# A mixture-of-experts stage split in two parts, with the last batch's gating between its tiles

**Profile.** One profiled execution on the slowest core, in us unless ns is written; L12 is line 12 of the kernel. 1 busy time (PEld: TensorE's weight loads), 2 busy tenths in 40 slices (PEclk: granted clock), 3 DMA queues, 4 the chain that ended last, 5 costly groups with the idle time before them and its releaser, 6 DMA issues.

```text
span 876.2 us, 19644 instructions
## 1 busy us (share of the span) xinstructions
PE 693.4 (79%) x5544; PEld 358.9 (41%) x5545; DVE 629.8 (72%) x1482; ACT 447.6 (51%) x695; POOL 312.0 (36%) x512
## 2 busy tenths in 40 slices
PE   5859999989988887988898989887502999998900
PEld 2343333333343332334333334322402988888800
DVE  6969788888978886798987898950560655555636
ACT  1340556775555564646555646557101666666604
POOL 3871132223112183131255321337033444444441
PEclk9985699999979898889989998979655999999955
DMA  9783435011001020110111110001011222221173
GB/s 319 242 292 115 140 107 183 16 45 44 19 27 38 9 79 20 43 45 1 45 53 33 54 45 1 2 14 36 4 44 53 62 60 63 61 57 55 40 192 96
DMA packets 58990, 62.45 MB, mean 71 GB/s; under 512 B 8338, under 2 KB 44696, under 8 KB 58784
## 3 DMA queue, kind: packets, MB, share of 16 engines
q1 hardware_dynamic: 54560, 52.93, 20.0%
q0 software_dynamic: 4352, 8.53, 3.0%
HBM read 34.67 MB, written 26.90 MB: 70 GB/s over the span
## 4 chain that ended last, share of the span: by engine, by line
PE 43%; DVE 28%; issue 12%; DVEq 7%; ACT 3%; DMA 2%; POOL 2%; SPq 0%; another core or an unknown queue 0%; ACTq 0%; POOLq 0%
PE banks L650 14%; DVE mx L988 12%; PE banks L607 9%; PE banks L632 6%; PE banks L602 3%; DVEq L1120 3%; PE banks L659 2%; DVE region L1125 2%; POOL pairs L1246 2%; DVEq L1130 2%; ACT region L770 2%; DVE region L1132 2%; PE banks L725 1%; DVE w_sb L856 1%; PE banks L713 1%
## 5 line engine op out<-in xcount | busy, mean ns | idle before, releaser
L988 DVE TENSOR_REDUCE mx<-banks 128x1 f32<-128x512 f32 (+3 forms) x640 | 365.2, 629 | 57.3 <-PE banks L607 49.5
L770 ACT ACTIVATE region<-banks 128x1024 f32<-128x1024 f32 (+3 forms) x256 | 200.9, 838 | 150.1 <-PE banks L632 147.7
L607 PE MATMUL banks<-region 64*128 64x512 bf16 (+3 forms) x768 | 202.0, 361 | 13.6 <-DVE mx L988 12.5
L632 PE MATMUL banks<-region 64*128 64x512 bf16 (+3 forms) x768 | 135.3, 349 | 16.2 <-ACT region L770 10.4
L650 PE MATMUL banks<-region 128*32 128x512 f32 (+3 forms) x1024 | 125.0, 563 | 1.7 <-POOL region L1255 1.6
L770 ACT ACTIVATE cs_sb<-banks 128x1024 f32<-128x1024 f32 (+2 forms) x128 | 90.3, 760 | 61.5 <-PE banks L632 61.0
L602 PE MATMUL banks<-mask_sb,half_sb 64*128 64x128 bf16 (+1 forms) x384 | 87.7, 255 | 36.1 <-DVE mx L988 25.2
L1266 POOL DMA_INDIRECT results<-region,dest x72 | 70.7, 982 | 96.9 <-DVE region L1138 91.4
L1125 DVE TENSOR_TENSOR region<-banks,b_sb 128x512 f32<-128x512 f32 x72 | 49.8, 691 | 73.2 <-PE banks L725 57.1
L1255 POOL TENSOR_SCALAR_AFFINE_SELECT region<-region 128x256 f32<-128x256 f32 x160 | 64.3, 408 | 99.2 <-ACT region L770 97.2
L632 PEld LDWEIGHTS banks<-region 64*128 64x128 bf16 x768 | 39.8, 96 | 126.7 <-issue 56.8
(11 more groups left out here) (152 smaller groups left out, 744.9 us busy)
## 6 DMA issues: line engine op xcount, KB each, us to landing
region<-stack SPq DMA_DIRECT2D x128, 112.0 KB
stack<-x_sb SPq DMA_DIRECT2D x16, 384.0 KB, 3.4
region<-pairs SPq DMA_DIRECT2D x72, 66.0 KB
stack<-x_sb SPq DMA_DIRECT2D x16, 256.0 KB, 3.8
xT_sb<-in_xT SPq DMA_DIRECT2D x4, 512.0 KB, 12.1
stack<-fill SPq DMA_DIRECT2D x2, 1024.0 KB, 10.5
stack<-x_sb SPq DMA_DIRECT2D x16, 128.0 KB, 2.8
w_sb<-in_w SPq DMA_DIRECT2D x1, 2048.0 KB, 10.4
```

The source lines that it names most:

```text
L607: last = mm(ring[:, bank, m * n:(m + 1) * n], qst[rows, v % NG, slot_, sb_ * P:(sb_ + 1) * P], kst[rows, v % NG, slot_, t0:t0 + n], start= ...
L632: last = mm(score[:, slot_, par, 0:n], kst[rows, u % NG, slot_, j * P:(j + 1) * P], qst[rows, u % NG, slot_, s0:s0 + n], start=True, stop= ...
L770: nc.scalar.activation(probs[i % 6][:, :, 0:n], score[:, i % 2, :, 0:n], ACT.Exp, scale=SCALE).then_inc(exp_done, 1)
L988: read(v.tensor_reduce(dst, src, AX.X, ALU.max, negate=True))
```

**Timings so far.**

| | us |
|---|---|
| median of 3 runs | 869.42 (865.66 to 870.08) |
| the profiled execution | 878.01, span 876.2 |
| TensorE busy | 693.4 (79% of the span) |
| VectorE busy | 629.8 (72%) |
| ScalarE busy | 447.6 (51%) |
| GpSimd busy | 312.0 (36%) |

**Reference program.**

```python
x = _layernorm(x + attention(x, W_Q, W_K, W_V, W_O))   # rotary Q and K, causal softmax

gate_probs = softmax(x @ Wg + bg)                      # 8 experts
_, top_idx = top_k(gate_probs, 2)
selected = gate_probs * one_hot(top_idx).sum(-2)
selected = selected / (selected.sum(-1, keepdims=True) + 1e-08)
h = gelu(einsum('bsf,efh->bseh', x, W1) + b1)          # W1: 8 x 128 x 512
y = einsum('bseh,ehf->bsef', h, W2) + b2               # W2: 8 x 512 x 128
x = _layernorm(x + einsum('bsef,bse->bsf', y, selected))
```

**Change tried.**

- The expert stage is planned in two parts. 40 tiles hold rows of the first three batches only; VectorE plans them during the last attention unit (event "TA"). The 32 tiles after them hold the rest and are planned from "TB" events once the last batch is ranked.
- The last batch's chain, its 16 scatters and the "TB" events run between the first 26 tiles, at most two chain events or two scatters to a tile.
- The results of the first three batches are read back while the last tiles run, and their sums and statistics run between tiles 62 and 70; only the last batch's follow the last tile.
- W1 is no longer kept in SBUF. A tile's W1, first bias and second bias (644 values in each of 128 rows) come by DMA, with its pairs, into one of 8 buffers; a load waits until the result of the tile 8 before it is out.
- ScalarE reads the first product from PSUM and adds the first bias inside gelu, in four instructions of 128 columns in place of one of 512; TensorE waits for each quarter. The weight copy on ScalarE, the first bias on VectorE and the cast of the destination rows are gone.

```diff
+EARLY = (2 * (B - 1) * BT - (E - 1)) // TL * TL
+LATE = NTILE - EARLY
+
+OLD = -(-(2 * (B - 1) * BT + E - 1) // TL) * TL
...
+            if u == NU - 1 and k == 4:
+                ev.append(("TA",))
     last = NU * NB - 1
     ev += [("PV", last), ("EV", 2 * NU - 1), ("OT", 2 * NU - 1)]
-    for _, events in sorted(after(B - 1).items()):
-        ev += events
+    ev.append(("END",))
+    for i, (_, events) in enumerate(sorted(after(B - 1).items())):
+        ev += [("TILE", i)] + events
...
+def tile_events():
+
+    groups = []
+    for e, r in EVENTS[END + 1:]:
+        if e[0] == "TILE":
+            groups.append([])
+        else:
+            groups[-1].append((e, r))
+    chain = [g for g in groups if g[0][0][0] != "SC"]
+    plan = {}
+    for i, g in enumerate(chain):
+        plan.setdefault(2 * i // 3, []).extend(g)
+    first = 2 * (len(chain) - 1) // 3 + 1
+    scatters = [e for g in groups if g[0][0][0] == "SC" for e in g]
+    for i, e in enumerate(scatters):
+        plan.setdefault(first + i // 2, []).append(e)
+    for i in range(4):
+        plan.setdefault(first + i, []).append((("TB", i), None))
+    done = max(plan)
+    assert done < EARLY - TL + 2
+
+    at = OLD + 6
+    for b in range(B - 1):
+        plan.setdefault(at + 3 * b, []).append((("ADD", b), None))
+        plan.setdefault(at + 3 * b + 1, []).append((("SUM", b, 0), None))
+        plan.setdefault(at + 3 * b + 2, []).append((("SUM", b, 1), None))
+    return plan
+
+
+TILE_EVENTS = tile_events()
...
+            def load_pairs(turn, k):
+                t = sp.value_load(tile_at[0:1, bass.ds(turn * TL + k, 1)], min_val=0, max_val=E * CAPT + SPARE - 1)
+                e = sp.value_load(expert[0:1, bass.ds(turn * TL + k, 1)], min_val=0, max_val=E - 1)
+                if not (isinstance(turn, int) and turn == 0):
+
+                    sp.wait_ge(result_out[k], turn * 16)
+                sp.dma_start(w1e[:, k, :], w1[bass.ds(e, 1)].rearrange("o p n -> p (o n)")).then_inc(pair_in[k], 16)
+                sp.dma_start(xg[:, k, :], pairs.rearrange("(t p) n -> t p n", p=P)[bass.ds(t, 1)]
+                             .rearrange("o p n -> p (o n)")).then_inc(pair_in[k], 16)
+
+            def load_back(b):
+                for k in range(2):
+                    sp.dma_start(back[b][:, k, :, :], results[k * B * S + b * S:k * B * S + (b + 1) * S, :]
+                                 .rearrange("(t p) n -> p t n", p=P)).then_inc(back_in[b], 16)
+
+
+            sp.wait_ge(tiles_ready, 1)
+            sp.wait_ge(pv_done, NB * (NU - 1))
+            for k in range(TL):
+                load_pairs(0, k)
+            with sp.Fori(1, EARLY // TL - 1) as turn:
+                for k in range(TL):
+                    load_pairs(turn, k)
+
             sp.wait_ge(pad_ready, 1)
             for e_ in range(E):
                 row = sp.value_load(pad_row[0:1, e_:e_ + 1], min_val=0, max_val=(E * CAPT - 1) * P)
                 sp.dma_start(pairs[bass.ds(row, P), :], pad[:, :]).then_inc(spare_in, 16)
-
-
-            sp.wait_ge(tiles_ready, 1)
+            for k in range(TL):
+                load_pairs(EARLY // TL - 1, k)
+
+            sp.wait_ge(tiles_ready, 2)
             sp.wait_ge(spare_in, 16 * (1 + E))
             sp.wait_ge(pairs_out, 16 * 2 * NT)
-
-            def load_pairs(turn, k):
-                t = sp.value_load(tile_at[0:1, bass.ds(turn * TL + k, 1)], min_val=0, max_val=E * CAPT + SPARE - 1)
-                if not isinstance(turn, int):
-
-                    sp.wait_ge(ys_ready, turn * TL + (k + 1 - TL))
-                sp.dma_start(xg[:, k, :], pairs.rearrange("(t p) n -> t p n", p=P)[bass.ds(t, 1)]
-                             .rearrange("o p n -> p (o n)")).then_inc(pair_in[k], 16)
-
-            for k in range(TL):
-                load_pairs(0, k)
-            with sp.Fori(1, NTILE // TL) as turn:
+            with sp.Fori(EARLY // TL, NTILE // TL - 1) as turn:
                 for k in range(TL):
                     load_pairs(turn, k)
+            for k in range(TL):
+                load_pairs(NTILE // TL - 1, k)
+                if k == 1:
+                    for i in range(TL):
+                        sp.wait_ge(result_out[i], 16 * (OLD // TL))
+                if k in (1, 3, 5):
+                    load_back(k // 2)
...
             for k in range(TL):
                 sp.wait_ge(result_out[k], 16 * (NTILE // TL))
-            for b in range(B):
-                for k in range(2):
-                    sp.dma_start(back[b][:, k, :, :], results[k * B * S + b * S:k * B * S + (b + 1) * S, :]
-                                 .rearrange("(t p) n -> p t n", p=P)).then_inc(back_in[b], 16)
+            load_back(B - 1)
...
             def stage_down(turn, k):
+                if first_late(turn, k):
+                    pe.wait_ge(tiles_ready, 2)
                 e = pe.value_load(expert[0:1, bass.ds(turn * TL + k, 1)], min_val=0, max_val=E - 1)
-                pe.wait_ge(gelu_done, turn * TL + (k + 1))
                 if not first_use(turn, k):
                     pe.wait_ge(y_read, turn * TL + (k - 1))
                 for hc in range(HC):
-                    last = mm(banks[:, 6 + k % 2, 0:D], hg[:, k % 2, hc * P:(hc + 1) * P],
+                    pe.wait_ge(gelu_done, turn * (TL * HC) + (k * HC + hc + 1))
+                    last = mm(down[k % 2], hg[:, k % 2, hc * P:(hc + 1) * P],
                               w2_sb[:, bass.ds(e, 1), hc, :].rearrange("p a n -> p (a n)"),
                               start=(hc == 0), stop=(hc == HC - 1))
                 last.then_inc(y_done, 1)
             def stage_up(turn, k):
-                pe.wait_ge(w1e_ready, turn * TL + (k + 1))
                 pe.wait_ge(xgT_ready, turn * TL + (k + 1))
                 if not first_use(turn, k):
-                    pe.wait_ge(hb_ready, turn * TL + (k - 1))
+                    pe.wait_ge(gelu_done, turn * (TL * HC) + (k - 1) * HC)
                 for hc in range(HC):
-                    last = mm(banks[:, 2 + k % 2, hc * P:(hc + 1) * P], w1e[:, k % 2, hc * P:(hc + 1) * P],
+                    last = mm(hidden[k % 2][:, hc * P:(hc + 1) * P], w1e[:, k, hc * P:(hc + 1) * P],
                               xgT[:, k % 2, :], start=(hc == 0), stop=(hc == HC - 1), skip_group_check=True)
                 last.then_inc(h_done, 1)
             def stage_tx(turn, k):
-                pe.wait_ge(pair_in[k], turn * 16 + 16)
-                if not first_use(turn, k):
-                    pe.wait_ge(xgT_ready, turn * TL + (k - 1))
-                nc.tensor.transpose(banks[:, k % 2, 0:P], xg[:, k, 0:D], id_sb[:, :]).then_inc(xg_turned, 1)
-
-            pipeline(pe, ((stage_down, 0), (stage_up, 2), (stage_tx, 3)))
+                pe.wait_ge(pair_in[k], turn * 32 + 32)
+                if not (isinstance(turn, int) and turn == k == 0):
+                    pe.wait_ge(xgT_ready, turn * TL + k)
+                nc.tensor.transpose(turned, xg[:, k, 0:D], id_sb[:, :]).then_inc(xg_turned, 1)
+
+            pipeline(pe, ((stage_down, 0), (stage_up, 2), (stage_tx, 3)), visit)
...
             def stage_gelu(turn, k):
-                act.wait_ge(hb_ready, turn * TL + (k + 1))
+                act.wait_ge(h_done, turn * TL + (k + 1))
                 if not first_use(turn, k):
                     act.wait_ge(y_done, turn * TL + (k - 1))
-                nc.scalar.activation(hg[:, k % 2, :], hb[:, k % 2, :], ACT.Gelu_apprx_tanh).then_inc(gelu_done, 1)
-
-            def stage_w1(turn, k):
-
-                e = act.value_load(expert[0:1, bass.ds(turn * TL + k, 1)], min_val=0, max_val=E - 1)
-                if not first_use(turn, k):
-                    act.wait_ge(h_done, turn * TL + (k - 1))
-                nc.scalar.copy(w1e[:, k % 2, :], w1_sb[:, bass.ds(e, 1), :].rearrange("p a n -> p (a n)")
-                               ).then_inc(w1e_ready, 1)
-
-            act.wait_ge(tiles_ready, 1)
-            act.wait_ge(late_in, 32)
-            pipeline(act, ((stage_tx, 2), (stage_gelu, 1), (stage_w1, 3)))
+                for hc in range(HC):
+                    cols = slice(hc * P, (hc + 1) * P)
+                    nc.scalar.activation(hg[:, k % 2, cols], hidden[k % 2][:, cols], ACT.Gelu_apprx_tanh,
+                                         bias=w1e[:, k, HID + hc:HID + hc + 1]).then_inc(gelu_done, 1)
+
+            pipeline(act, ((stage_tx, 2), (stage_gelu, 1)), visit)
...
+            def early_tiles():
+
+                ve.wait_ge(route, 2 + (B - 1) * PER_ROUTE)
...
+                v.tensor_tensor(tile_at[:, 0:EARLY], expert_f[:, 1, 0:EARLY], tiles_sb[:, 0:EARLY], ALU.add
+                                ).then_inc(tiles_ready, 1)
+            def late_tiles(part):
+
+                late = ends[:, :, :].rearrange("p t e -> p (t e)")[:, 0:LATE * 2 * E].rearrange(
+                    "p (t e) -> p t e", t=LATE)
+                if part == 0:
+                    ve.wait_ge(route, 2 + B * PER_ROUTE)
...
```

(148 more changed lines are left out.)

122 lines of the change are left out of this document (85 added, 37 removed).

**Estimate beforehand.** TensorE was taken to bound the expert stage. Gains of 54 us at the start and 17 at the end, less 10, 10 and 5, gave 46 us: from 869.4 to about 824 us, range 803 to 848.

**After the run.** The edit saved 2.9% of the run time.

| | before | after |
|---|---|---|
| median (range) | 868.14 us (865.66 to 870.08, 4 runs) | 842.44 us (840.52 to 844.85, 4 runs) |
| the profiled execution | 878.01, span 876.2 | 840.52, span 838.7 |

The ratio of the times is 0.9707, with a 95% interval of 0.9665 to 0.9749: 25.7 us less, where 45 were forecast.

The account below looks back on a forecast made before the run.

Parts of the forecast that it names:

- the forecast allowed 25: Expert stage: costs set against the gains, 10 us chain work, 10 us scatter lag, 5 us switches and early read-back.
- The start: Between attention's last read and the first tile: forty tiles follow attention at once, taking about 54 us off the path.
- The end: After the last result's transfer starts: only one batch's sums, statistics and store left, 24 of 41.4 us, gaining 17.
- The last batch's chain between the tiles: Expert stage: TensorE still does the last batch's transposes and products between the tiles, allowed 10 us.
- TensorE bounds: Expert stage: TensorE sets the pace, busy 38.52 of 40 us, some 19 tiles at 2.08 us each.
- the passes taken off VectorE and ScalarE are worth nothing: Expert stage: dropping VectorE's bias pass and ScalarE's weight copy gains nothing while TensorE bounds.
- a load with its read at up to 1.2 us of SyncE's time: Expert stage: SyncE's cost per load, from 50.6 us waited in 57 loads, 0.89 of each 2.08 us.
- a risk of 66 us, given 5%: Expert stage: doubled SyncE loads and late weights make tiles 3.0 us, ending near 890 us; slower by over 0.5%: 0.05.
- the forecast's 40 us: Expert stage before the change: profile window with TensorE busy 38.52 us, in which some 19 tiles pass.
- The burst of scatters, ten us: Eight tiles: GpSimd issues two scatters beside each result, 3.8 against 2.08 us; 14 us lag, buffers hide some 4.
- The read-back among the last tiles, five us with the function switches: Last tiles: early read-back sharing queues with their weights, plus switches of ScalarE's function, cost 5 us together.

**Why the prediction was right, and where its sum was not.**

The time of 842.4 us lies in the range forecast (803 to 848) and the direction was right, but 25.7 us came where 45 were forecast. The main cause of the outcome: the first tiles no longer wait for the last batch, so the expert stage starts 52 us sooner after attention, and the end after the last result is 19 us shorter; but the stage itself, from the first tile's transpose on TensorE to the last result's scatter, takes 38.5 us more (201.0 in place of 162.5), and the forecast allowed 25. The largest part of this that the runs tie to a cause is the one queue in which SyncE starts everything, in order: two register reads and two transfers a tile, the transfers that pad the experts' last rows, the read-back. With one of the two register reads left out the stage lost 13.5 us.

Tiles are counted from 0, a stretch runs from the start of one tile's transpose to that of another, and each kernel has one profile; stretches that an edit cannot reach differed by up to 2.7 us.

- **The start.** That 54 us of waiting for the last batch would leave the path was right: from attention's last read to the first tile's transpose it was 54.9 us and is 3.3.
- **The end.** A gain of 17 us after the last result was forecast; it fell from 41.4 to 22.4 us, a gain of 19.0.
- **The last batch's chain between the tiles.** Ten us were allowed for TensorE's part of it; tiles 0 to 31 took 10.6 us more. The size was right partly by luck: up to tile 25 they took 62.5 us in place of 54.4, and with SyncE's one read left out 57.9, so 4.6 of these 8.1 us were SyncE's. TensorE's own part was not separated.
- **"TensorE bounds", and the passes taken off VectorE and ScalarE are worth nothing.** This step fell. The forecast put a load with its read at up to 1.2 us of SyncE's time; two make 2.4, more than the 2.08 us of a tile, and yet the sum held nothing for it. That SyncE could pace the stage stood only as a risk of 66 us, given 5%; it came as a part of that. SyncE needs 2.16 us a load in straight code (instructions written out one by one) and about 2.32 in a hardware loop, 2.47 on average over the loads of tiles 40 to 63 with the loop's turns, and tiles 33 to 62 took 68.4 us where it had been 65.4. With one of the two register reads left out (a buffer then always gets the same expert's weights, whichever the tile needs) and all bytes still moved, a load took 1.48 to 1.55 us, these tiles 59.8 us and the whole stage 13.5 us less, and the kernel 824.8 us. With the weights' bytes cut to a fifth (W1 stays that of the first eight tiles) and all instructions kept, the time stayed at 843.3 us. So it is the issue, not the transfer. A second error hid part of this: those 59.8 us are 5.6 less than before, so something in the change did make the tiles faster where SyncE let them. How much of it is the bias pass and the weight copy was not tried alone. Over tiles 43 to 58, in the loop on TensorE in both, it is 2.09 us a tile against 2.29 before (2.16 without one stall of 1.9 us). The 1.90 us of a tile seen elsewhere belong to straight code, and there the kernel before took 1.90 to 2.04 us too. (The 2.08 us are its usual spacing in the loop; 18.6 tiles in the forecast's 40 us make 2.15.)
- **The burst of scatters, ten us.** The size was right by luck. Tiles 31 to 33 took 11.8 us more, but two delays stand side by side there: GpSimd's lag, which was in the sum, and SyncE's eight pad transfers between two loads, 11.6 us from one load to the next, which was not. With the pads on ScalarE the gap fell from 15.9 to 7.2 us, with the scatters spread over twice the tiles to 13.1, with both to 3.9. In the stage the first took 2.1 us less and the second 2.9 more, neither clear of what profiles differ by, and both together 7.4 less; part of the delay had moved to tile 40, whose load waited 3.8 us for the scatters that now ended later. Before the change such pads stood where TensorE was idle anyway (8.21 us from 647.68 on).
- **The read-back among the last tiles, five us with the function switches.** This is the term that was sized worst: from tile 62 to the last result's scatter the stage took 13.1 us more. (The switches are two more table loads on ScalarE than before, 1.28 us each.) VectorE's waits of 7.35, 4.20 and 4.19 us for GpSimd's half of the sums look like the cause. With VectorE's half two tiles later the stretch lost only 2.9 us, but two of the waits came back inside another instruction: scaling a result took VectorE 2.57 and 2.09 us beside GpSimd's sums in place of 0.29. That the read-back shares the queues with the weights, as the forecast had it, is not it: with the weights' bytes cut to a fifth the stretch still took 37.8 us of 38.4. What the rows show besides is SyncE's queue again: with six transfers of the read-back among them, the loads of tiles 65 to 71 took 19.7 us, where six loads at 2.16 us would take 13.0. How the 13.1 us divide is open. So up to 13 of the 19 us that the end gained were paid before it.

These add up to what was seen: -51.7 + 10.6 + 11.8 + 3.1 + 13.1 - 19.0 is -32 us from attention's end in the two profiles. That the medians differ by 25.7 is put down to attention, whose end moved between 606.6 and 617.4 us from profile to profile; this is argued and not shown, since the timed executions have no profile. The change touches attention in little more than the planning of the first 40 tiles in its last unit, which took 69.6 us in both (from its first row maximum to attention's last read). TensorE's mean granted clock over the first 600 us was 0.90 in the two profiles where attention ended last and 0.92 in the two where it ended first; why is open.

The Trainium skill, page "DMA: Bandwidth & Descriptors", section "Issuing engines are not separate DMA queues", says that starting transfers from several engines at once saves only the time that the starting takes, usually small beside the transfer. This case shows that it need not be small: with its register reads, address steps and two starts of 0.33 us each, a tile's load took SyncE 2.16 us or more, while the transfer engines were busy 0.67 of the time. No run here started the loads from a second engine. The Trainium skill, same page, section "Latency and other measured facts", gives about 600 ns as the floor of a `tensor_load`, the name that the trace gives to SyncE's register read. This case's trace does not agree; its row of the reads of the expert's number (least, median and most, in ns) says 262 to 379:

```profile
L556 SPq TENSOR_LOAD <-expert x72: 262/268/379, 611.3 to 800.0; - x72
```

With its address steps and gaps such a read had cost 0.68 us (2.16 less 1.48).

**What to carry to other kernels.**

When work moves from a compute engine to a transfer, price the engine that starts it as a stage of the pipeline: register reads, address steps and starts in one order, per tile, against the slowest other engine. When it has no slack left, everything else in its queue (pads, read-back) lands on the path in full, unless another delay stands beside it; so remove such delays in pairs before calling one of them harmless, and see whether the delay has only moved. Do not take the longest idle time next to an event for the cost of that event; and when an edit removes a wait, see whether another instruction has grown by as much. Compare tiles in straight code with tiles in straight code, and loops with loops.

**What was not expected of the hardware.**

- A gap on TensorE costs twice. After the 11.5 us from tile 31's transpose to tile 32's, the next tile took 4.46 us in place of 1.90. The granted clock, 1.00 in the twenty us up to 700, was 0.56 on average over the next ten, that is mostly at the lower of its two levels (1.2 and 2.4 GHz), and 0.93 over the ten after those; at the lower level a product's eight matmuls took up to 2.07 us, where they take 1.06 to 1.15 otherwise. The timeline and the windows of the changed kernel:

```profile
693.54 0.33 PE L787 MATMUL banks<-id_sb,region 128*128 128x128 f32 x1 [0.37 <-DMA region<-pairs]
705.00 0.48 PE L787 MATMUL banks<-id_sb,region 128*128 128x128 f32 x1 [8.54 <-DMA region<-pairs]
709.46 0.42 PE L787 MATMUL banks<-id_sb,region 128*128 128x128 f32 x1
```

```profile
690.00:700.00 10.00, 4.75 (x34) 4.00 (x34) 1.34 (x4) 2.62 (x10) 7.58 (x8) 1.00 0.48 140
700.00:710.00 10.00, 4.59 (x20) 4.30 (x21) 0.58 (x2) 1.39 (x6) 2.82 (x4) 0.56 0.58 159
710.00:720.00 10.00, 10.00 (x85) 10.00 (x85) 2.89 (x10) 6.48 (x25) 4.32 (x5) 0.93 0.76 213
```

- A VectorE instruction that reads and writes SBUF alone ended only with GpSimd's sum of 128x1024 values beside it. With VectorE's half of the early sums two tiles later, two scalings of a result, 0.29 us in the median of 72, took 2.57 and 2.09 us. They ended at 800.05 and 807.63 us, GpSimd's sums at 799.95 and 807.54. Why is not shown here. In the profile this counts as busy time and not as a wait.

- Gelu in four instructions of 128 columns, read from PSUM with the bias added, is dearer than in one of 512 from SBUF without it: 82.8 us of ScalarE's time over the stage in place of 45.4, with 378 ns for one of 128 and 630 for one of 512. How much of this is the splitting was not separated. It did not matter here, since ScalarE waited 98.3 us for the transposes.
